# Decays of a state-space layer: sums on TensorE against running sums spread by DMA

**Profile.** The page is one execution under the profiler, slowest core; times in us unless marked ns, Lnnn a source line. Parts: engine busy times, 40 slices in busy tenths (PEclk is TensorE's granted clock), DMA queues, the critical chain, the costliest instruction groups (busy, mean ns, idle before and its releaser), DMA issues. The chain is left out here.

```text
span 9381.4 us, 115465 instructions
## 1 busy us (share of the span) xinstructions
PE 7875.5 (84%) x26503; PEld 3655.9 (39%) x26503; DVE 7106.6 (76%) x9882; ACT 4763.9 (51%) x8521; POOL 5043.7 (54%) x3150
## 2 busy tenths in 40 slices
PE   4888888888888878885987999998878887888878
PEld 1333333333333333332333444443544444544435
DVE  3999999999999999995665888886127776577741
ACT  3555555555555555553005555555335555455551
POOL 0888888888888888882670000000006666366620
PEclk7999999999999999998998999999879999799989
DMA  2333333333333333331001000000420000100005
GB/s 84 91 94 92 92 94 93 93 92 93 92 92 93 94 92 93 93 92 56 0 0 54 9 1 10 1 1 3 144 76 11 9 9 8 45 9 9 9 3 179
DMA packets 288121, 541.07 MB, mean 58 GB/s; under 512 B 40236, under 2 KB 41848, under 8 KB 283160
## 3 DMA queue, kind: packets, MB, share of 16 engines
q1 hardware_dynamic: 287766, 537.41, 18.7%
HBM read 490.83 MB, written 46.47 MB: 57 GB/s over the span
## 5 line engine op out<-in xcount | busy, mean ns | idle before, releaser
L1076 POOL TENSOR_TENSOR m_seen<-m_state,m_c_wide 128x1024 f32<-128x1024 f32 x1024 | 2405.5, 2355 | 539.4 <-DVE m_state L984 513.0
L752 PE MATMUL m_y_ps<-m_seen,k_ident 128*128 128x512 f32 x4096 | 2104.1, 638 | 1.9 <-POOL m_seen L1076 1.9
L860 ACT ACTIVATE m_fade_ps<-m_dt,m_decay 128x512 f32<-128x512 f32 x2051 | 1396.2, 688 | 1171.0 <-DVE m_state L984 1166.1
L984 DVE TENSOR_TENSOR_SCAN m_state<-m_fade_ps,m_carried,m_driven 128x512 f32<-128x512 f32 x1536 | 1887.9, 1267 | 100.1 <-ACT m_fade_ps L860 100.1
L752 PEld LDWEIGHTS m_y_ps<-m_seen,k_ident 128*128 128x128 f32 x4096 | 798.8, 200 | 854.4 <-issue 778.6
L1536 ACT ACTIVATE at_weight<-at_score_ps,at_below 128x512 f32<-128x512 f32 x1024 | 703.5, 687 | 641.7 <-PE at_score_ps L1474 520.5
L959 DVE TENSOR_TENSOR m_driven<-m_dtu,m_b_ps 128x1024 f32<-128x1024 f32 x768 | 919.7, 1204 | 19.1 <-DVE m_state L984 15.6
L741 PE MATMUL m_b_ps<-m_bc,m_pick 128*128 128x512 bf16 x770 | 303.6, 401 | 575.6 <-DVE m_driven L959 574.8
L1561 DVE TENSOR_TENSOR at_w_low<-at_weight,at_w_high 128x512 f16<-128x512 f32 x1024 | 727.7, 711 | 35.2
L984 DVE TENSOR_TENSOR_SCAN m_state<-m_fade_ps,m_carried,m_pooled 128x512 f32<-128x512 f32 x512 | 633.2, 1268 | 48.2 <-ACT m_fade_ps L860 45.6
L1068 POOL TENSOR_TENSOR m_pooled<-m_dtu,m_b_copy 128x1024 f32<-128x1024 f32 x256 | 602.5, 2354 | 18.5 <-DMA m_b_copy<-rows_dram 16.8
(11 more groups left out here) (509 smaller groups left out, 15025.8 us busy)
## 6 DMA issues: line engine op xcount, KB each, us to landing
m_c_wide<-rows_dram SPq DMA_DIRECT2D x1027, 256.0 KB, 3.2
m_b_copy<-rows_dram SPq DMA_DIRECT2D x257, 256.0 KB, 4.0
f2x_ring<-in_L_ffn_weight SPq DMA_DIRECT2D x32, 1024.0 KB, 5.9
f3x_ring<-in_L_ffn_weight SPq DMA_DIRECT2D x32, 1024.0 KB, 5.5
normed_dram<-ln_normed SPq DMA_DIRECT2D x97, 256.0 KB, 2.0
m_normed<-normed_dram SPq DMA_DIRECT2D x66, 256.0 KB, 3.5
k_x<-in_x SPq DMA_DIRECT2D x8, 1024.0 KB, 12.4
m_again<-normed_dram SPq DMA_DIRECT2D x32, 256.0 KB, 3.5
```

What stands on the lines that cost most here:

```text
L752: nc.tensor.matmul(y_ps[h][:], const.ident[:], seen[:, n % AHEAD, h, :], start=False, stop=(n == NS - 1)).then_inc(y_done, 1)
L860: nc.scalar.activation(fade_ps[k % BANKS][:], dt[v][:, h, :], ACT.Exp, scale=decay[:, h, n:n + 1]).then_inc(fade_done, 1)
L984: nc.vector.tensor_tensor_scan(state[:, n % AHEAD, h, :], fade_ps[(2 * n + h) % BANKS][:], source, carried[v][:, h, n:n + 1], ALU.mult, AL ...
L1076: nc.gpsimd.tensor_tensor(seen[:, n % AHEAD, :, :], state[:, n % AHEAD, :, :], c_wide[:, n % AHEAD, :].unsqueeze(1).to_broadcast([CH, HALV ...
```

**Timings so far.**

| what | value |
|---|---|
| median of 3 runs | 9385.36 us (9383.15 to 9387.46) |
| the profiled execution's own time | 9383.14 us |
| its span in the profile | 9381.4 us |
| TensorE matmuls busy | 7875.5 us (84%) |
| VectorE busy | 7106.6 us (76%) |
| GpSimd busy | 5043.7 us (54%) |
| ScalarE busy | 4763.9 us (51%) |
| granted TensorE clock, mean | 0.933 of full speed |

**Computes.**

```python
z, xbc, dt = split(x @ in_proj)            # 256, 256 + 2*64, 4 heads
xbc = silu(conv1d(xbc, taps=4) + conv_b)
xh, B, C = split(xbc)
dt = softplus(dt + dt_bias); dA = dt * -exp(A_log)
Acs = cumsum(dA)                           # within a chunk
Y_diag = (C . B) * exp(Acs[l] - Acs[s]) [l >= s]  applied to xh * dt
states = B * exp(Acs[-1] - Acs) * (xh * dt)       # summed over a chunk
Y_off  = (C . previous state) * exp(Acs)
y = Y_diag + Y_off + xh * D
yg = y * silu(z)
out = (yg * rsqrt(mean(yg * yg) + 1e-5) * norm_w) @ out_proj
```

**Patch.** The per-token scalar that held dA now holds its running sum within the chunk. Ahead of the tiles, TensorE forms all running sums in one product and transposes them, VectorE copies them out, and a DMA writes them to DRAM as rows. For each tile the DMA queue loads these rows spread over all 128 partitions (`wide`, 1 MB) and in head pairs (`pairs`, 0.5 MB). ScalarE takes relu(own sum - row) for each head, then exp of its negative, and exp of `pairs`. The products into `seg_ps` and `fade_ps` and GpSimd's two spreading operations are gone. `seg_ps` and `pre_ps` have two banks each; C.B lands in the bank of the transposes. ScalarE now works on decays two chunks ahead. VectorE multiplies the state by its keep flag ahead of the skip term and of one convolution step.

```diff
+                    nc.tensor.matmul(sum_ps[2][:], upto[:], flat, start=True, stop=True).then_inc(sums_done, 1)
...
+                    for b in range(SUBS):
+                        last = nc.tensor.transpose(turn_rows[:, b, :], run[:, chunk(b, CH)], const.ident[:])
...
+                    sp.dma_start(rows_dram.rearrange("o (b r t) -> (o r) b t", b=SUBS, t=CH), rows_out[:]
+                                 ).then_inc(rows_kept, 16)
...
-        pre_ps = part.ps("pre_ps", [CH, TILE])
-        seg_ps = part.ps("seg_ps", [CH, HEADS, CH])
-        fade_ps = part.ps("fade_ps", [CH, HALVES, CH])
-        turn_ps = part.ps("turn_ps", [CH, 3, CH])
-        cb_ps = part.ps("cb_ps", [CH, CH])
+        pre_ps = [part.ps(f"pre_ps{k}", [CH, TILE]) for k in range(2)]
+        seg_ps = [part.ps(f"seg_ps{k}", [CH, HEADS, CH]) for k in range(2)]
+        turn_ps = part.ps("turn_ps", [CH, 4, CH])
...
+                def load_rows(t, k):
+                    at = placed(sp, t)
+
+                    sp.wait_ge(mix_exp, LEAD + SUBS * (t - 1))
+                    sp.dma_start(wide[k][:].rearrange("p u h t -> p (u h t)"),
+                                 rows_dram[0:1, bass.ds(at * ROWS, ROWS)].to_broadcast([CH, ROWS])
+                                 ).then_inc(wide_loaded[k], 16)
+                    by_pair = rows_dram[0:1, bass.ds(at * ROWS, ROWS)].rearrange("o (g q t) -> o g q t", q=2, t=CH)
+                    for q in range(2):
+                        sp.dma_start(pairs[k][NS * q:NS * (q + 1), :, :],
+                                     by_pair[:, :, q, :].to_broadcast([NS, SUBS * HALVES, CH])
+                                     ).then_inc(wide_loaded[k], 16)
...
-                def decays(t, k, u):
...
-                    for p in range(HALVES):
-                        pair = da_wide[k][:, sub(u), 2 * p:2 * p + 2, :].rearrange("s h n -> s (h n)")
-                        last = nc.tensor.matmul(fade_ps[:, p, :], pair, upto[:], start=True, stop=True)
-                    last.then_inc(fade_done, 1)
-                    pe.wait_ge(mix_done, LEAD + c)
-                    pe.wait_ge(da_upto_done, LEAD + c + 1)
-                    nc.tensor.matmul(seg_ps[:].rearrange("s h t -> s (h t)"), after[:],
-                                     da_upto[u][:].rearrange("j h t -> j (h t)"), start=True, stop=True
-                                     ).then_inc(seg_done, 1)
...
-                def decays(t, u):
+                def decays(t, k, u):
                     c = 4 * t + u
-                    act.wait_ge(fade_done, LEAD + c + 1)
+                    if u == 0:
+                        act.wait_ge(wide_loaded[k], 3 * 16 * loads(t, k))
+                        act.wait_ge(now_done, LEAD + t + 1)
+
+                    act.wait_ge(mix_done, LEAD + c - 1)
+                    for h in range(HEADS):
+                        last = nc.scalar.activation(seg_ps[u % 2][:, h, :], wide[k][:, sub(u), h, :], ACT.Relu,
+                                                    bias=now[k][:, sub(u), RUN, h:h + 1], scale=-1.0)
+                    last.then_inc(gap_done, 1)
...
+                    nc.scalar.activation(c_fade[u][:], pairs[k][:, HALVES * sub(u):HALVES * (sub(u) + 1), :], ACT.Exp
+                                         ).then_inc(c_exp, 1)
+                    act.wait_ge(gap_done, LEAD + c + 1)
+                    nc.scalar.activation(seg_ps[u % 2][:], seg_ps[u % 2][:], ACT.Exp, scale=-1.0).then_inc(mix_exp, 1)
...
-                    decays(t, 1)
+                    decays(t, k, 2)
                     if before:
                         squares(t - 1)
-                    decays(t, 2)
+                    decays(t, k, 3)
                     if after_this:
                         silus(t, 1 - k)
-                    decays(t, 3)
...
-                def segments(t, k, u):
...
-                    nc.gpsimd.tensor_tensor(da_upto[u][:], upto[:].unsqueeze(1).to_broadcast(wide),
...
-                        nc.gpsimd.tensor_copy(da_wide[k][:], now[k][:, :, DA, :].unsqueeze(3).to_broadcast(
-                            [CH, SUBS, HEADS, NS])).then_inc(da_wide_done, 1)
```

More of the change, by code:

```diff
@@ L1965, in build_ssd @@
     ALMOST_ONE = 1.0 - 2.0 ** -23
-    DT, DA, LEFT, DCH = range(4)
+    DT, RUN, LEFT, DCH = range(4)
     edge = TILE if back else 0
@@ L2011, in build_ssd @@
             dt_ps = pre.ps("dt_ps", [CH, NT * SUBS, HEADS])
-            sum_ps = [pre.ps(f"sum_ps{k}", [CH, TILE]) for k in range(2)]
+            sum_ps = [pre.ps(f"sum_ps{k}", [CH, TILE]) for k in range(3)]
+            turn_rows = pre.ps("turn_rows", [CH, SUBS, CH])
+            run = pre.sb("run", [CH, TILE])
+            rows_out = pre.sb("rows_out", [CH, SUBS, CH])
             BLOCK = TOK // 2
@@ L2139, in _ @@
                     dve.wait_ge(da_done, 1)
-                    nc.vector.tensor_copy(scalars[:, :, DA, :], da[:]).then_inc(dt_step, 1)
+                    dve.wait_ge(sums_done, 2)
+                    nc.vector.tensor_copy(run[:], sum_ps[2][:]).then_inc(run_done, 1)
+                    nc.vector.tensor_copy(scalars[:, :, RUN, :], sum_ps[2][:].rearrange("p (s h) -> p s h", h=HEADS)
+                                          ).then_inc(dt_step, 1)
+                    dve.wait_ge(run_turned, 1)
+                    nc.vector.tensor_copy(rows_out[:], turn_rows[:]).then_inc(rows_made, 1)
                     dve.wait_ge(sums_exp, 2)
@@ L2152, in build_ssd @@
         now = [part.sb(f"now{k}", [CH, SUBS, 4, HEADS]) for k in range(2)]
-        da_upto = [part.sb(f"da_upto{u}", [CH, HEADS, CH]) for u in range(SUBS)]
+        wide = [part.sb(f"wide{k}", [CH, SUBS, HEADS, CH]) for k in range(2)]
+        pairs = [part.sb(f"pairs{k}", [CH, SUBS * HALVES, CH]) for k in range(2)]
         mix = [part.sb(f"mix{u}", [CH, HEADS, CH]) for u in range(SUBS)]
@@ L2193, in build_ssd @@
         N = len(ORDER)
-        def fill(t, what):
[L2197 to L2204, removed]
+        FILLS = [(-2, "X0"), (-2, "X1"), (-2, "BC"), (-1, "Z0"), (-1, "Z1"), (-1, "X0"), (-1, "X1"), (-1, "BC"),
+                 (0, "Z0"), (0, "Z1"), (0, "X0"), (0, "X1"), (0, "BC")]
@@ new lines, in build_ssd, with drains @@
+        FILLS += [(t, what) for t in range(1, NT - 2) for what in ORDER]
+        FILLS += [(NT - 2, what) for what in ("Z0", "Z1", "MS", "OUT")]
+        FILLS += [(NT - 1, what) for what in ("MS", "OUT", "MS_LAST", "OUT_LAST")]
+        FIRST = FILLS.index((1, "Z0"))
+        def fill(t, what):
+            if isinstance(t, int):
+                return FILLS.index((t, what))
+            return FIRST + (t - 1) * N + ORDER.index(what)
+        def drains(t, what):
+            if isinstance(t, int):
+                return sum(1 for _, w in FILLS[:FILLS.index((t, what))] if not w.startswith("OUT"))
+            return FIRST + (t - 1) * (N - 1) + ORDER.index(what)
@@ new lines, in adds, with bank, bank_free @@
+        def adds(t):
+            return t - 1
+        def bank(t, k, what):
+            if isinstance(t, int):
+                return pre_ps[fill(t, what) % 2]
+            return pre_ps[(FIRST + (k - 1) * N + ORDER.index(what)) % 2]
+        def bank_free(t, what):
+            if isinstance(t, int):
+                if fill(t, what) < 2:
+                    return pre_drained, 0
+                t, what = FILLS[fill(t, what) - 2]
+                if what.startswith("OUT"):
+                    return added, adds(t) + 1
+                return pre_drained, drains(t, what) + 1
+            if what == "Z1":
+                return added, adds(t - 1) + 1
+            if what == "Z0":
+                return pre_drained, drains(t - 1, "BC") + 1
+            return pre_drained, drains(t, ORDER[ORDER.index(what) - 2]) + 1
@@ L2315, in chunk_out, with mean_square, project @@
                     last.then_inc(y_done, 1)
-                def mean_square(t, what, r):
+                def mean_square(t, k, what, r):
                     pe.wait_ge(square_added, LEAD + r + 1)
-                    into_pre(t, what, [(const.mean[:], square_sum[:])])
-                def project(t, what, r):
+                    into_pre(t, k, what, [(const.mean[:], square_sum[:])])
+                def project(t, k, what, r):
                     pe.wait_ge(normed, LEAD + HALVES * (r + 1))
-                    into_pre(t, what, [(out_w[:, h, :], y[:, h, :]) for h in range(HALVES)])
+                    into_pre(t, k, what, [(out_w[:, h, :], y[:, h, :]) for h in range(HALVES)])
                 def tile(t, k):
@@ L2339, in tile @@
                     chunk_out(t, k, 1)
-                    decays(t, k, 3)
                     if before:
-                        mean_square(t, "MS", t - 1)
+                        mean_square(t, k, "MS", t - 1)
                     chunk_in(t, k, 3)
@@ L2361, in _ @@
                     prepare(-1, what, 1, 1)
-                decays(0, 0, 0)
                 prepare(-1, "BC", 1, 1)
@@ L2429, in squares, with rstds @@
```

(48 more changed lines are left out.)

107 lines of the change are left out of this document (45 added, 62 removed).

**Outcome.** Change in run time: -2.4%.

The changed kernel took 9156.74 us (median of 4 runs, 9150.42 to 9163.12) against 9386.41 us for the kernel before, run beside it (9383.15 to 9390.12). The ratio is 0.9755, with a 95% interval of 0.9738 to 0.9772: 229.7 us less.

A forecast was written before the change was run, and what follows sets the result against it. TensorE was taken to set the pace, with a new floor of about 22 us by VectorE and ScalarE. 192 us saved less 10 us of preparation gave 9203 us, a quieter GpSimd 9195; range 9095 to 9295.

The forecast's parts named there:

- TensorE, in order and nearly full, sets the pace: In layer 3's two passes, TensorE's in-order list, 24.7 us busy of a 28.5 us tile, sets the tile's time.
- VectorE's wait for C.B goes nearly whole: VectorE's 3.2 us a tile of waiting for C.B behind the decay sums nearly vanishes; its other idle time stays.
- the 7.1 us of sums: TensorE's work per tile on the decay sums, which the change removes.
- ScalarE's decays ahead of the silus: ScalarE doing the last chunk's decays before the silus delays norm, output projection and next C.B: tile 25.5, floor 22 us.
- TensorE is left with 17.6 us a tile: TensorE's busy time per tile once 7.1 us of sums leave its 24.7 us.
- 16 relus at 0.27 to 0.30 us: Relus of 128 columns added to ScalarE: 4.3 to 4.8 us a tile, some 21.4 us in all.
- A little less VectorE time beside a quieter GpSimd: VectorE's operations ease once GpSimd stops spreading dA, taking the forecast from 9203 to 9195 us.
- 5 us of preparation a pass: Running sums' product, transposes, copies and DMA round trip ahead of the tiles: 5 us a pass, 10 us in all.
- The rival: All engines wait for ScalarE, or rows arrive late: 29 us tiles, 9430 us; slower at 8%.
- The 3 us a tile: Forecast saving in each of 64 tiles, 28.5 to 25.5 us, 192 us in all.

**Why the prediction was right in its time and only in part in its mechanism.**

The prediction gave 9195 us, in a range of 9095 to 9295, and the kernel takes 9157 us. The reasons for it hold only in part.

**The main cause of the result.** TensorE works through one list in order. In the kernel before, that list held the decay sums, and it stood behind one bank of projections that ScalarE drains. The change took the sums out, gave the projections a second bank, and let ScalarE make the decays two chunks ahead. The gain of 230 us needs these together. Four kernels show the bank and the sums; all four have VectorE's new order:

| VectorE's new order in all four | one projection bank | two projection banks |
|---|---|---|
| sums on TensorE | 9375 us | 9410 us |
| decays by DMA, and ScalarE two chunks ahead | 9513 us | 9157 us |

Beside the sums the second bank brings no time back: 35 us slower. Beside the decays by DMA it is worth 356 us, because with one bank TensorE there waits 4.4 us a tile for ScalarE's drains, as ScalarE does 2.0 us of relus and exponentials ahead of the last one. That this drain was the place was shown by moving it alone ahead of those: with one bank the kernel went from 9513 to 9342 us. That is 45 us less than the kernel before and 32 us less than the first cell, so the decays by DMA pay with one bank too, if the drain comes early. The rest of the gain is ScalarE's order: with both banks and the decays by DMA, but with ScalarE's old order, the kernel takes 9281 us. In the first cell C.B has a bank of its own, and in the other three it lies in the bank of the transposes, where VectorE takes it up only behind the last of them; what that costs was not separated.

**What the granted clock does to these cells.** The tiles of one trace do the same work at different granted clocks. The tiles named here lie in the middle of a pass; the first and the last are shorter in most kernels, so a mean over the pass can lie lower. Two tiles of the kernel with the sums and two banks:

```profile
core 0: us, PE busy (x) PEld busy (x) DVE busy (x) ACT busy (x) POOL busy (x), PEclk, DMA share, GB/s
7334.70:7362.60 27.90, 24.25 (x118) 13.88 (x117) 22.16 (x47) 16.82 (x28) 20.27 (x19) 1.00 0.03 9
7362.60:7393.60 31.00, 27.39 (x118) 15.38 (x117) 21.26 (x47) 16.81 (x28) 19.40 (x19) 0.89 0.03 8
```

Two tiles of the changed kernel, same columns:

```profile
7423.60:7448.40 24.80, 20.29 (x93) 11.02 (x94) 21.72 (x46) 21.28 (x45) 13.94 (x14) 0.93 0.23 74
7448.40:7473.60 25.20, 22.91 (x93) 12.77 (x94) 21.23 (x47) 19.93 (x40) 13.45 (x14) 0.80 0.23 73
```

| kernel | tile at the higher clock | tile at a lower clock | TensorE busy |
|---|---|---|---|
| before | 28.4 us at 1.00 | 29.4 us at 0.94 | 24.4 and 25.7 us |
| VectorE's new order alone | 28.6 us at 1.00 | none | 24.6 us |
| the same with two banks, sums on TensorE | 27.9 us at 1.00 | 31.0 us at 0.89 | 24.2 and 27.4 us |
| decays by DMA, one bank, VectorE's old order | 28.6 us at 0.94 | 32.8 us at 0.69 | 20.6 and 27.2 us |
| the changed kernel | 24.8 us at 0.93 | 25.0 to 25.4 us at 0.80 | 20.3 and 22.9 us |

With the sums on TensorE the tile follows TensorE's busy time: 3.2 us more of it made the tile 3.1 us longer, and in the kernel before 1.3 us made it 1.0 us longer. In the changed kernel 2.6 us more made it 0.2 to 0.6 us longer: TensorE's time paces it hardly any more. And the loss of the half changes is in part the clock's: at a granted clock of 1.00 the second bank beside the sums takes 0.7 us off a tile, which over 64 tiles is an estimate of 45 us. Why the clock falls in one tile and not in the next, no run here separates.

Point by point:

- *"TensorE, in order and nearly full, sets the pace": right for the kernel before,* where the tile lengthens with TensorE's busy time. It does not follow that taking work away is enough. With one bank, the kernel without the sums is slower than before, and giving TensorE unread products of about their size back made it faster, from 9513 to 9464 us.
- *VectorE's wait for C.B goes nearly whole once the 7.1 us of sums are gone, with the second bank counted as nothing beyond: the step that failed.* The wait went from 3.2 to 0.7 us a tile, as said. But with the sums gone and one bank it doubled to 6.7 us, and with the sums and two banks it was 5.1 us. Only with both is it short: 0.5 us with ScalarE's old order, 0.7 us in the changed kernel. Beside the decays by DMA the bank is worth 356 us, of which 171 can also be had by the earlier drain.
- *ScalarE's decays ahead of the silus lengthen the chain and hold the tile at 25.5 us: wrong in sign.* ScalarE's new order, which puts them there and works two chunks ahead, saves 124 us. In the old order VectorE waits 1.2 us a tile for the exponentials, and in the new one never.
- *TensorE is left with 17.6 us a tile: mis-sized.* It is busy 21.5 us. In 200 us it did 736 products in place of 807, the granted clock fell from 0.97 to 0.86, and a projection took 811 ns on average in place of 624.
- *16 relus at 0.27 to 0.30 us: nearly right.* Four follow each other in 1.23 us, so 0.31 each, and ScalarE is busy 20.9 us where 21.4 was forecast. The Trainium skill, "ScalarE: Activation LUTs", section "What ACT_TABLE_LOAD costs", gives an ACTIVATE with a bias pointer 280 ns plus 0.833 ns an element, of which 93 ns overlap with the next; for 128 elements that is an estimate of 294 ns, and the trace's 0.31 us agrees within some 5%. Its section "Table sets: the hidden batching unit" says that relu is in every table set, and the trace agrees: there are still two table loads a tile, 1283 ns each, as before.
- *A little less VectorE time beside a quieter GpSimd: right.* VectorE is busy 0.6 us a tile less. Its new order alone gave nothing: the reset of the state fell from 916 to 353 ns, and the convolution rose from 1038 to 1096 ns a step. Without GpSimd's spreading, in the same order, the convolution takes 1027 ns, nine times a tile.
- *5 us of preparation a pass: right,* 4.4 us.
- *The rival, that ScalarE becomes the engine which all wait for, or that the rows come late:* the 1.5 MB a tile never delayed anything, as the relus have no idle time ahead of them. The first half is what happens with one bank, at 30.2 us a tile. So the rival was real, and the second bank is what averted it.

That the time came out in the range is luck in part. The 3 us a tile were worked out as VectorE's wait for C.B, with nothing for the second bank and a loss from ScalarE's order, while the measured 3.7 us need the bank and gain from that order. The two misses had opposite signs: a bank counted at nothing, and 3.9 us a tile more on TensorE than said, which by then hardly cost anything.

What stays open: what paces the tile of 24.8 us now. ScalarE's total time does not (2 us less of it gave 0.2 us), TensorE's hardly does, and VectorE is busy 21.3 us of it. How much of the gain from the decays belongs to GpSimd's lighter list and how much to TensorE's was not tried, nor was a second bank for the sums beside a second one for the projections.

**What to carry to other kernels.**

In this kernel of in-order engines, what a product's place in the list waits for mattered as much as the product's own time: before removing work from the fullest engine, also list for every operation behind it which buffer it needs and where in another engine's list that buffer is released. A change that takes work from one engine and adds it to another can delay what the other releases: here it did, and a second copy of the buffer gave 356 us back, the release moved ahead of the new work 171. A test of each part alone would have thrown away both halves of this one, so test the pairs as well. And compare the granted clocks before a part is called worthless: two banks beside the sums look 35 us slower, and at the same clock of 1.00 each tile is 0.7 us shorter.

**What the runs showed of the hardware.**

- With one bank and the decays by DMA, unread work on TensorE went with a higher clock and a shorter kernel: 599 products in 200 us at a granted clock of 0.83 took 9513 us, and with 782 products in 200 us at 0.96 the kernel took 9464. In the changed kernel the low level follows a gap at the start of a tile. TensorE's rows in the timeline of a tile's start and middle:

```profile
7400.79 0.68 PE L2359 MATMUL sf_y_ps<-sf_c_fade,sf_state 128*128 128x128 f32 x4 [1.61 <-DVE sf_y L2603]
...
7401.99 1.88 PE L2310 MATMUL sf_pre_ps<-sf_xh,sf_in_w 128*128 128x512 f32 x2
...
7411.76 1.13 PE L2310 MATMUL sf_pre_ps<-sf_xh,sf_in_w 128*128 128x512 f32 x2
```

  After 1.61 us of idling two halves of a projection take 1.88 us; ten microseconds on, another pair takes 1.13 us. One 512-column product took 592 ns at least and 1223 ns at most in these passes, the two levels of 2.4 and 1.2 GHz. The Trainium skill, "TensorE: Matmul & The Clock Gate", Part 1, section "What's actually happening", says that the throttled state is the default and that activity releases it; the two kernels with one bank agree, 0.83 against 0.96.
- A multiplication of 128 x 256 by a flag took 916 ns on VectorE where it ran beside GpSimd's gating, and 353 ns where GpSimd was idle. A step of the convolution (128 x 512) took 0.74 us ahead of that gating and 1.32 us beside it, and GpSimd's gating itself went from 1292 to 1494 ns.
- A load of 1 MB of rows spread over 128 partitions landed 4.4 us after its issue, and each of the two loads of head pairs 6.2 us after (medians of the forward pass), with 24% of the DMA engines' time in use.
